# A long convolution between two feed-forward blocks: bin planes turned, second stage widened, constants and residual moved

## The diff under test

- The planes `yh` and the filter's spectrum are turned: the bin is innermost, in runs of 8 (products) or 4 (copies), and the inverse stage's stationary operand is contiguous.
- The second stage takes 256 columns per matmul (real and imaginary part together) with two matrices per bin instead of three; `B` has a third plane, the negated imaginary part, which VectorE writes. Its tiles are four bins wide (two banks), 12 instead of 24.
- ScalarE copies the spectrum straight into two of the three planes, and VectorE multiplies it there; the buffers `X` are gone.
- Of the inverse stage's 16 copies, ScalarE takes 12 and VectorE 4 (8 and 8 before).
- The constants `g` and `f` are loaded in the last down phase of the first feed-forward; the result goes to `s_x2` in four pieces; the first block of the second feed-forward is loaded and normalized ahead of the reload of `wd`.

```diff
@@ -25,7 +25,7 @@
 NGRP = NCH
 NFFT, NS, NR = 12288, 48, 96
 S1E = P // 8
-S2E = NS // 2
+S2E = NS // 4
 I1E = P // 8
 I2E = 16
 WCH = 4
@@ -40,7 +40,7 @@
     c_f = np.concatenate([np.cos(ang), -np.sin(ang)], axis=1)
     g = np.exp(-2j * np.pi * (n1p[:, None, None] * (s[None, :, None] + 0.5) / NFFT
                               + n1p[:, None, None] * n[None, None, :] / P))
-    c_g = np.stack([g.real, g.imag, -g.imag], axis=2)
+    c_g = np.stack([g.real, g.imag], axis=2)
     a = 2 * np.pi * np.outer(n, n) / P
     c_w = np.concatenate([np.cos(a), np.sin(a)], axis=1)
     th = 2 * np.pi * (s[:, None, None] + 0.5) * (n[None, :, None] + 128 * np.arange(64)[None, None, :]) / NFFT
...
@@ -101,18 +101,17 @@
-        self.g = self.at("g_sb", NS * 3 * P, BF16, 17408)
-        self.B = self.at("B", P * NR, BF16, 54464)
+        self.g = self.at("g_sb", NS * 2 * P, BF16, 17408)
+        self.B = self.at("B", P * 3 * NS, BF16, 42176)
-        self.X = [self.at(f"X{i}", 2048, BF16, 107712 + 4096 * i) for i in (0, 1)]
...
@@ -183,12 +184,15 @@
                 g.wait_ge(s["x1_out"], 64 * NBLK)
                 g.wait_ge(s["down"], 8 * NBLK)
             else:
-                g.wait_ge(self.x2_out, 16 * grp)
+                for q in range(4):
+                    g.wait_ge(self.x2_out[q], 16 * grp)
             g.dma_start(out=self.x1[:, :], in_=self.s_x1[grp, :, :, :].rearrange("p j c -> p (j c)")
                         ).then_inc(self.x1_in, 16)
-            g.wait_ge(self.c_x2, I2E * (grp + 1))
-            g.dma_start(out=self.s_x2.rearrange("j p d -> p j d")[:, :, grp * P:(grp + 1) * P],
-                        in_=self.x1.rearrange("p (j c) -> p j c", j=64)).then_inc(self.x2_out, 16)
+            for q in range(4):
+                g.wait_ge(self.c_x2, I2E * grp + 4 * (q + 1))
+                g.dma_start(out=self.s_x2.rearrange("j p d -> p j d")[:, 16 * q:16 * q + 16, grp * P:(grp + 1) * P],
+                            in_=self.x1[:, 16 * q * P:16 * (q + 1) * P].rearrange("p (j c) -> p j c", j=16)
+                            ).then_inc(self.x2_out[q], 16)
 
     def load_x(self, g, i):
         g.dma_start(out=self.xb[i % 2].rearrange("p (j c) -> p j c", j=4),
...
@@ -235,9 +239,17 @@
         s = self.fs[tag]
         f1 = tag == "f1"
         if not f1:
+            sy.wait_ge(self.c_i2, I2E * NGRP)
             self.load_x2(sy, 0)
+            self.transposes(sy, tag, 0)
+            n = NHT * DIM // WCH
+            for q in range(WCH):
+                if q == 3:
+                    for piece in range(4):
+                        sy.wait_ge(self.x2_out[piece], 16 * NGRP)
+                sy.dma_start(out=self.w["d"][:, q * n:(q + 1) * n], in_=self.s_w["d"][:, q * n:(q + 1) * n]
+                             ).then_inc(self.w_back["d"][q], 16)
             self.load_x2(sy, 1)
-            self.transposes(sy, tag, 0)
         for i in range(NBLK):
             if f1 and i:
                 self.store_ln2(sy, i - 1)
@@ -250,6 +262,11 @@
                                      ).then_inc(self.w_dump, 16)
             if i + 1 < NBLK:
                 self.transposes(sy, tag, i + 1)
+            if f1 and i == NBLK - 1:
+                sy.wait_ge(s["up"], NHT * NBLK)
+                sy.wait_ge(self.w_dump, 16 * 3 * WCH)
+                sy.dma_start(out=self.g[:, :], in_=self.c_in["c_g"][:, :]).then_inc(self.c_cst, 16)
+                sy.dma_start(out=self.f[:, :], in_=self.c_in["c_f"][:, :]).then_inc(self.c_cst, 16)
             for k in range(8):
                 m = 8 * i + k
                 if f1 and k % 2 == 1:
...
@@ -281,9 +299,6 @@
 
     def conv_sync(self, sy):
         s = self.fs["f1"]
-        sy.wait_ge(self.w_dump, 16 * 3 * WCH)
-        sy.dma_start(out=self.g[:, :], in_=self.c_in["c_g"][:, :]).then_inc(self.c_cst, 16)
-        sy.dma_start(out=self.f[:, :], in_=self.c_in["c_f"][:, :]).then_inc(self.c_cst, 16)
         for slot in range(3):
             sy.wait_ge(s["o%d" % slot], 16 * ((4 * NBLK - slot + 2) // 3))
         self.load_win(sy, 0)
...
@@ -315,12 +330,6 @@
         for q in range(WCH):
             sy.dma_start(out=self.w["u"][:, q * n:(q + 1) * n], in_=self.s_w["u"][:, q * n:(q + 1) * n]
                          ).then_inc(self.w_back["u"][q], 16)
-        sy.wait_ge(self.c_i2, I2E * NGRP)
-        sy.wait_ge(self.x2_out, 16 * NGRP)
-        for q in range(WCH):
-            sy.dma_start(out=self.w["d"][:, q * n:(q + 1) * n], in_=self.s_w["d"][:, q * n:(q + 1) * n]
-                         ).then_inc(self.w_back["d"][q], 16)
-
     def load_win(self, sy, grp):
         sy.dma_start(out=self.win[:, :], in_=self.s_win[grp, :, :, :].rearrange("p j c -> p (j c)")
                      ).then_inc(self.win_in, 16)
...
@@ -348,8 +357,8 @@
 
     def t_group_tensor(self, t, grp):
         winv = self.twin.rearrange("p (j c) -> p j c", j=64)
-        Bv = self.tB.rearrange("p (k c) -> p k c", c=P)
-        gv = self.tg.rearrange("p (s a q) -> p s a q", s=NS, a=3)
+        Bv = self.tB.rearrange("p (a k c) -> p a k c", a=3, c=P)
+        gv = self.tg.rearrange("p (s a q) -> p s a q", s=NS, a=2)
         t.wait_ge(self.t_in, 32 * (grp + 1))
         for e in range(S1E):
             pb = self.pair[2 + e % 2]
@@ -363,23 +372,20 @@
                                    self.tf[64 * l:64 * l + 32, :], start=True, stop=True,
                                    tile_position=(64 * l, 64 * l))
             ins.then_inc(self.t_s1, 1)
-        t.wait_ge(self.t_s1s, S1E // 2 * (grp + 1))
-        t.wait_ge(self.t_s1v, S1E // 2 * (grp + 1))
         for e in range(S2E):
-            pb = self.pb[e % 4]
             u = S2E * grp + e
-            if u >= 4:
-                t.wait_ge(self.t_s2s if e % 2 == 0 else self.t_s2v, (u - 4) // 2 + 1)
-            self.s2_matmuls(t, pb, gv, Bv, e).then_inc(self.t_s2, 1)
+            if e in (0, 3):
+                t.wait_ge(self.t_neg, 2 * grp + (1 if e == 0 else 2))
+            if u >= 2:
+                t.wait_ge(self.t_s2s if e % 2 == 0 else self.t_s2v, (u - 2) // 2 + 1)
+            self.s2_matmuls(t, self.pair[e % 2], gv, Bv, e).then_inc(self.t_s2, 1)
 
     def s2_matmuls(self, t, pb, gv, Bv, e):
-        for sq in (0, 1):
-            k = 2 * e + sq
-            re, im = pb[:, 256 * sq:256 * sq + 128], pb[:, 256 * sq + 128:256 * sq + 256]
-            t.matmul(re, gv[:, k, 0, :], Bv[:, k, :], start=True, stop=False)
-            t.matmul(re, gv[:, k, 2, :], Bv[:, NS + k, :], start=False, stop=True)
-            t.matmul(im, gv[:, k, 1, :], Bv[:, k, :], start=True, stop=False)
-            ins = t.matmul(im, gv[:, k, 0, :], Bv[:, NS + k, :], start=False, stop=True)
+        for sq in range(4):
+            k = 4 * e + sq
+            o = pb[:, 256 * sq:256 * sq + 256]
+            t.matmul(o, gv[:, k, 0, :], Bv[:, 1:3, k, :], start=True, stop=False)
+            ins = t.matmul(o, gv[:, k, 1, :], Bv[:, 0:2, k, :], start=False, stop=True)
         return ins
 
     def ffn_tensor(self, t, tag):
@@ -398,8 +404,8 @@
             t.wait_ge(self.t_s2s, S2E // 2 * NGRP)
             t.wait_ge(self.t_s2v, S2E // 2 * NGRP)
         else:
-            t.wait_ge(self.c_zs, I1E // 2 * NGRP)
-            t.wait_ge(self.c_zv, I1E // 2 * NGRP)
+            t.wait_ge(self.c_zs, 12 * NGRP)
+            t.wait_ge(self.c_zv, 4 * NGRP)
             t.wait_ge(self.c_x2, I2E * NGRP)
         for i in range(NBLK):
             t.wait_ge(s["tr"], 64 * (i + 1))
@@ -454,31 +460,34 @@
             ins.then_inc(self.c_s1, 1)
 
     def s2_tensor(self, t, grp):
-        Bv = self.B.rearrange("p (k c) -> p k c", c=P)
-        gv = self.g.rearrange("p (s a q) -> p s a q", s=NS, a=3)
-        t.wait_ge(self.c_b, S1E * (grp + 1))
+        Bv = self.B.rearrange("p (a k c) -> p a k c", a=3, c=P)
+        gv = self.g.rearrange("p (s a q) -> p s a q", s=NS, a=2)
         for e in range(S2E):
-            if e >= 4:
-                t.wait_ge(self.c_x, S2E * grp + e - 3)
-            self.s2_matmuls(t, self.pb[e % 4], gv, Bv, e).then_inc(self.c_s2, 1)
+            if e in (0, 3):
+                t.wait_ge(self.c_neg, 2 * grp + (1 if e == 0 else 2))
+            if e >= 2:
+                t.wait_ge(self.c_x, S2E * grp + e - 1)
+            self.s2_matmuls(t, self.pair[e % 2], gv, Bv, e).then_inc(self.c_s2, 1)
 
     def inverse_tensor(self, t, grp):
-        yv = self.yh[:, 0:176 * P].rearrange("p (k c) -> p k c", c=P)
         hv = self.yh[0:NR, 3 * NS * P:].rearrange("p (n q) -> p n q", n=P)
         zv = self.Z.rearrange("p (n c) -> p n c", c=P)
         t.wait_ge(self.c_mul, 6 * (grp + 1))
         for e in range(I1E):
             pb = self.pair[e % 2]
             if e >= 2:
-                t.wait_ge(self.c_zs if e % 2 == 0 else self.c_zv, I1E // 2 * grp + (e - 2) // 2 + 1)
+                if (e - 2) % 4 == 3:
+                    t.wait_ge(self.c_zv, 4 * grp + (e - 1) // 4)
+                else:
+                    t.wait_ge(self.c_zs, 12 * grp + (e - 1) - (e - 1) // 4)
```

(102 more changed lines are left out.)

## What the kernel has to compute

```python
def _ffn(x, w_gate, w_up, w_down):      # weights int32, scaled by 1/127; DIM 1024, HIDDEN 3072
    gate = einsum('bsd,hd->bsh', x, wg)
    up = einsum('bsd,hd->bsh', x, wu)
    return einsum('bsh,dh->bsd', silu(gate) * up, wd)

def _attn(x, t):                        # x (8, 8192, 1024), t (4096, 1024)
    xf = rfft(x, n=8192, axis=1)
    tf = rfft(t, n=8192, axis=0)
    return irfft(xf * tf[None], n=8192, axis=1)

x = x + 0.5 * _ffn(layernorm(x), w_gate, w_up, w_down)
x = x + _attn(layernorm(x), t)
x = x + 0.5 * _ffn(layernorm(x), w_gate, w_up, w_down)
```

## The kernel as it stood

| what | value |
|---|---|
| three runs, median (lowest, highest) | 5185.57 us (5158.49, 5819.47) |
| profiled execution | 5163.94 us; span of the slowest core 5162.3 us |
| PE, DVE, ACT busy | 93%, 32%, 16% of the span |
| granted TensorE clock, mean of the slowest core | 0.937 |
| filter transform | about 0 to 390 us; convolution about 2433 to 3112 us |
| TensorE's wait for the first window load, before the convolution | 45.5 us |
| weight loads of the inverse stage (L477, stride of 128 elements) | 265 ns mean |
| ScalarE copies of 512, 768 and 1024 columns | 599, 804, 1007 ns |
| VectorE products and sums of 1024 and 2048 elements, bf16 in SBUF | 685, 1225 ns |
| VectorE copy of 1024 fp32 columns out of PSUM | 1221 ns |

### One profiled run, no edit

The page is one execution under the profiler, slowest core; times in us unless marked ns, Lnnn a source line. Parts: engine busy times, 40 slices in busy tenths (PEclk is TensorE's granted clock), DMA queues, the critical chain, the costliest instruction groups (busy, mean ns, idle before and its releaser), DMA issues.

```text
span 5162.3 us, 70914 instructions; the slowest of 8 cores (5135.4 to 5162.3 us)
## 1 busy us (share of the span) xinstructions
PE 4802.5 (93%) x28672; PEld 2581.6 (50%) x28672; DVE 1640.0 (32%) x3008; ACT 830.7 (16%) x1313; POOL 53.4 (1%) x64
## 2 busy tenths in 40 slices
PE   4689999999999999996888885999999999999999
PEld 4574444444444444443787772444444444444444
DVE  2343333333333333331555552222222222222221
ACT  1231111111111111111434330111111111111111
POOL 0000000000000000000000000000000000000000
PEclk8669999999999999997787777999999999999999
DMA  7534511111211111113324353111111111111110
GB/s 155 136 101 95 180 35 33 35 37 36 38 36 33 33 33 33 33 25 117 127 83 142 96 171 98 33 33 33 33 33 35 38 37 35 35 35 35 35 35 19
DMA packets 331104, 316.13 MB, mean 61 GB/s; under 512 B 273952, under 2 KB 274080, under 8 KB 323232
## 3 DMA queue, kind: packets, MB, share of 16 engines
q1 hardware_dynamic: 314464, 233.99, 15.4%
q0 software_dynamic: 16320, 77.60, 7.8%
HBM read 194.10 MB, written 127.93 MB: 62 GB/s over the span
## 4 chain that ended last, share of the span: by engine, by line
PE 88%; DMA 5%; DVE 4%; ACT 1%; issue 1%; SPq 0%; DVEq 0%; ACTq 0%; POOLq 0%
PE pair L414 26%; PE pair L433 26%; PE pair L421 26%; PE pair L477 3%; PE pair L478 2%; DMA s_that<-tX 2%; PE pair L362 2%; PE pair L451 1%; DMA T<-s_that 1%; PE pair L493 1%; DVE tB L524 1%; ACT B L524 1%; PE pair L379 1%; DVE pq L645 1%; DMA tf_sb<-c_f 1%
## 5 line engine op out<-in xcount | busy, mean ns | idle before, releaser
L414 PE MATMUL pair<-xnT,wg_sb 128*128 128x512 bf16 x6144 | 1453.0, 379 | 60.7 <-DMA xnT<-ln 58.7
L421 PE MATMUL pair<-xnT,wu_sb 128*128 128x512 bf16 x6144 | 1451.4, 379 | 0.0
L433 PE MATMUL pair<-wd_sb,hid 128*128 128x512 bf16 x6144 | 1331.3, 379 | 0.0
L589 DVE TENSOR_TENSOR hid<-hid,pair 128x512 bf16<-128x512 bf16 x768 | 528.0, 687 | 1703.7 <-PE pair L421 1686.1
L691 ACT ACTIVATE hid<-pair 128x512 bf16<-128x512 f32 x768 | 458.5, 597 | 3507.4 <-PE pair L414 3503.6
L414 PEld LDWEIGHTS pair<-xnT,wg_sb 128*128 128x128 bf16 x6144 | 601.3, 98 | 786.5 <-issue 62.7
L421 PEld LDWEIGHTS pair<-xnT,wu_sb 128*128 128x128 bf16 x6144 | 601.3, 98 | 725.1 <-issue 0.5
L433 PEld LDWEIGHTS pair<-wd_sb,hid 128*128 128x128 bf16 x6144 | 601.2, 98 | 724.9
L619 DVE SCALAR_TENSOR_TENSOR res<-pair,xb 128x512 f32<-128x512 f32 x128 | 88.6, 692 | 576.0 <-PE pair L433 576.0
L477 PE MATMUL pair<-wi_sb,yh 128*128 128x128 bf16 x1024 | 253.3, 294 | 12.1 <-DVE yh L652 12.1
L477 PEld LDWEIGHTS pair<-wi_sb,yh 128*128 128x128 bf16 x1024 | 251.7, 265 | 12.9 <-issue 12.3
(11 more groups left out here) (52 smaller groups left out, 2277.7 us busy)
## 6 DMA issues: line engine op xcount, KB each, us to landing
out<-res SPq DMA_DIRECT2D x128, 256.0 KB, 2.0
s_that<-tX SPq DMA_DIRECT2D x48, 512.0 KB, 3.7
T<-s_that SPq DMA_DIRECT2D x48, 512.0 KB, 5.6
xb<-xw POOLq DMA_DIRECT2D x16, 1024.0 KB, 10.5
s_x<-xb SPq DMA_DIRECT2D x64, 256.0 KB, 2.3
s_win<-lnout SPq DMA_DIRECT2D x64, 256.0 KB, 2.5
x<-s_x POOLq DMA_DIRECT2D x8, 2048.0 KB, 9.7
win<-s_win SPq DMA_DIRECT2D x8, 2048.0 KB, 8.0
```

Source lines behind the costliest of these rows:

```text
L414: ins = t.matmul(pg[q][:, :], wg[:, ht, c, :], xt[:, c, :], start=(c == 0), stop=(c == NCH - 1))
L421: ins = t.matmul(pu[q][:, :], wu[:, ht, c, :], xt[:, c, :], start=(c == 0), stop=(c == NCH - 1))
L433: ins = t.matmul(pd[k % 4][:, :], hid[:, hc, tt * P:(tt + 1) * P], wd[:, hc, dh * 512:(dh + 1) * 512], start=(hc == 0), stop=(hc == NHT - 1))
L589: v.tensor_mul(h, h, self.pb[2 + ht % 2][:, :]).then_inc(s["hid"], 1)
```

## On the chip

Run time went down by 4.0%.

| | before | after |
|---|---|---|
| median of all runs | 5176.86 us (4 runs) | 4963.64 us (4 runs) |
| lowest | 5158.49 us | 4956.19 us |
| profiled execution; span of the slowest core | 5163.94; 5162.3 us | 4963.01; 4961.5 us |
| granted TensorE clock, mean of the slowest core | 0.937 | 0.947 |
| busy PE, DVE, ACT | 93%, 32%, 16% | 94%, 33%, 17% |

The ratio is 0.9595 (95% interval 0.9552 to 0.9638), so the kernel is faster. In some executions the cores of one die are granted a lower clock and take longer; the ratios, and the times and spans quoted for the experiments, come from executions and dies without this.

The account below looks back on a forecast made before the run. The prediction took the convolution's eight rounds as the main target, their inverse stage bound by TensorE. From 5,164 us, gains of 168, 15 and about 26 us, less some 8 for negations, left about 4,965 us, range 4,900 to 5,090.

Parts of the forecast that it names:

- Contiguous weights bring a tile of 16 matmuls to 0.9 us, and copies then set a pace near 1.15 us, 18 to 19 us a group.: Convolution's inverse stage: contiguous weight loads leave ScalarE's copy and handover as pace; 16 tiles take 18 to 19 us, not 32.
- The second stage runs at ScalarE's pace, 14 us, and the products end about when the first stage does.: Convolution's second stage: direct copies into the planes, 12 near 1.15 us, 14 us instead of near 27; products take 30 us.
- A round falls to 62 us.: Convolution: each of its eight rounds, between the same VectorE copy of two neighbours, falls from 83.8 to about 62 us.
- Seven rounds at 22 us and 14 in the last, 168 us together.: Whole convolution: gain of 22 us in each of seven rounds and 14 in the last, 168 us together.
- The first window's wait shrinks by 15 us.: Wait for the convolution's first window: constants loaded earlier shorten it by about 15 us.
- The wait before the second feed-forward shrinks by 26 us.: Before the second feed-forward: residual pieces and the earlier block load cut about 26 of 58.7 us.
- Negations in the filter's transform cost 8 us.: Filter stage: the added negations cost some 8 us.
- The rival, that products on runs of eight elements lose VectorE's rate,: Convolution's products: 7.6 us a chunk, eating most of the round's gain, about 5,095 us; strongest rival, no chance of its own.

## Review

### Why the prediction was right

The forecast was 4,965 us and the measured median is 4963.64. The main cause is the layout of the stationary operand in the convolution's inverse stage. With its turn alone undone, so that its weights are strided again, the kernel's span was 5060.4 us instead of 4961.5: 98.9 of the 200.8 us that the change gained. The granted clock does not explain this, since it was 0.945 in that run against 0.947. The second cause is that the second stage's copies no longer wait for the products: with that one wait put back, the median span of cores 0 to 3 rose from 4951.5 to 5012.1 us, by 60.6 us. The queue orders are worth 28.3 us: with the constants loaded after the first feed-forward again, and the reload of `wd` queued ahead of the second feed-forward's first block, the span was 4989.8 us. These three add to 187.8 of 200.8 us. The rest is 7.0 and 12.4 us by which the first window's wait and the wait before the second feed-forward stayed shorter with the orders put back, less 3.6 us by which the first feed-forward ended later: 203.6 in all, 3 us above the whole. Such a sum takes the parts as independent of each other, which no run shows. The 12 to 4 split of the inverse's copies and the tiles of four bins were not undone by themselves; with the wide matmuls alone split again the time rose by 6.6 us, no more than the executions differ among themselves.

Step by step:

- *Contiguous weights bring a tile of 16 matmuls to 0.9 us, and copies then set a pace near 1.15 us, 18 to 19 us a group.* Right in size, 19.3 us, though the pace is not that of the copies alone. In the changed kernel's inverse stage the TensorE timeline shows matmuls every 0.055 us, 0.89 us a tile, and a wait for a copy after each second tile:

```profile
2479.33 0.22 PE L486 MATMUL pair<-wi_sb,yh 128*128 128x128 bf16 x1 [0.35 <-DVE Z L544]
2479.39 0.22 PE L487 MATMUL pair<-wi_sb,yh 128*128 128x128 bf16 x1
2479.44 0.22 PE L486 MATMUL pair<-wi_sb,yh 128*128 128x128 bf16 x1
...
2481.63 0.22 PE L486 MATMUL pair<-wi_sb,yh 128*128 128x128 bf16 x1 [0.35 <-ACT Z L544]
```

The copies, in turn, wait for TensorE (timelines of ScalarE and of VectorE):

```profile
2480.48 1.92 ACT L544 CAST Z<-pair 96x1024 bf16<-96x1024 f32 x2 [0.40 <-PE pair L487]
2483.69 1.01 ACT L544 CAST Z<-pair 96x1024 bf16<-96x1024 f32 x1 [1.29 <-PE pair L487]
...
2482.79 1.22 DVE L544 CAST Z<-pair 96x1024 bf16<-96x1024 f32 x1 [3.60 <-PE pair L487]
```

Before, the pace was 124 ns a matmul. Sixteen tiles now take 4 x 4.82 = 19.3 us (VectorE's copies, one in four tiles, stood 4.82 us apart), instead of about 31.7 us (253.3 us over 8 groups); the 12.4 us between them are also an eighth of the 98.9 us. The stage has changed its limit, from TensorE to the round trip through its two PSUM buffers: a tile can start only when the copy of the tile two before it is done. So two tiles take one tile's matmuls, its copy and the waits between them: 2.30 us (2479.33 to 2481.63) with a copy of ScalarE in the chain, 2.53 us (to the next such start at 2484.16) with VectorE's of 1.22 us. ScalarE is busy for 3 of 4.82 us, so the copies do not fill the stage either. By this working, an estimate from these rows, faster matmuls would still shorten the round trip; neither that nor a third buffer was run.
- *The second stage runs at ScalarE's pace, 14 us, and the products end about when the first stage does.* Right: 14.1 us, two copies of 1.01 us every 2.28 us, and the products ended 1.2 us before the first stage's last copy. This is why the products, unchanged at 27 us, left the path: they now run under the second and the first stage together.
- *A round falls to 62 us.* Right, 62.1 us.
- *Seven rounds at 22 us and 14 in the last, 168 us together.* Too much. From the first stage's start to the last addition the convolution took 677.9 us before (2433.2 to 3111.1) and 522.4 after (2420.7 to 2943.1), 155.5 less. Eight rounds have six full intervals, each 21.3 us shorter (83.5 to 62.2); the interval to the last group, which has no next first stage, gained 9.0 us, the way in 5.2 and the way out 13.5.
- *The first window's wait shrinks by 15 us.* Right, 16.1 us: 45.5 to 29.4.
- *The wait before the second feed-forward shrinks by 26 us.* Undersized: 58.7 to 25.6, 33.1 us. The wait from VectorE's last addition to the block's arrival fell from 39.6 to 7.0 us. With the queue order put back, 20.7 of the 33.1 us returned, because the block's load stood behind the reload of `wd` again. The other 12.4 us go with what that run left changed: the block's piece of the residual is stored early, and most of the reload does not wait for the store. How they divide was not run.
- *Negations in the filter's transform cost 8 us.* Oversized: the first feed-forward ended 3.6 us later (2387.7 to 2391.3). The negations' own wait grew by 5.9 us, and the transform's wait for its constants at the start shrank by 4.9 us (28.7 to 23.8 us); the remaining 2.6 us were not traced.

So the forecast came out within 2 us because an oversized term (12.5 us too much in the convolution) met others of the opposite sign (7.1, 4.4 and 1.1 us): 168 + 15 + 26 - 8 = 201 was forecast, and 155.5 + 16.1 + 33.1 - 3.6 = 201.1 was measured. The mechanisms were right in the main; that close a hit was partly luck.

*The rival, that products on runs of eight elements lose VectorE's rate,* did not happen: 1225 and 684 ns in runs of eight, 1226 and 685 with the channel innermost, and ScalarE's copy in runs of four took 1013 ns against 1012. The Trainium skill, page "VectorE: DVE Perf Modes", section "What auto-detection actually checks", says that the engine takes its mode of two elements a step if every tensor is 16-bit with a step of one or minus one, and names no run length there; the trace agrees in that runs of eight cost the same as the layout without them.

On the layout the Trainium skill has two statements. The Trainium skill, page "SBUF — State Buffer", section "Door 1: The DMA port swizzle", says that SBUF has lines of 16 bytes and that accesses which cross to a new line each time pay for it; the inverse stage is in line with it, since its weights stood 256 bytes apart and cost 124 ns a matmul against 55. The Trainium skill, page "TensorE: Matmul & The Clock Gate", section "Weight-path perf modes — Fast Weight Load (FWL) and DoubleRow", lets the fast weight load read columns "packed or strided"; here weights 128 elements apart took 265 ns a load against 104, so a stride is at least not free, and the measurement decides. Which of the two mechanisms costs the time, no run here tells.

### What to carry to other kernels

Where each stationary operand is used for only 128 columns, look at the mean of the weight loads: a layout that makes them contiguous cut such a stage from 31.7 to 19.3 us a group here, and the turning could be moved into copies and products that kept their rate on runs of four and eight elements. Then ask what becomes the limit: here it is the round trip of a tile and its copy through two buffers, in which TensorE and ScalarE both wait. Where an engine's copies wait for buffers that a later consumer frees, a destination that needs no freeing takes the consumer off the path, provided that other work can cover it. And count the repeats of a loop's full rounds from the trace, since the first and the last are not full.

### What was not expected of the hardware

In this trace the pace of matmuls with strided weights does not follow TensorE's clock. Windows of the kernel before, in one inverse stage (us, PE busy and matmuls that touch the window, granted clock, DMA share, GB/s):

```profile
2491.40:2493.40 2.00, 2.00 (x17) 0.50 0.66 139
2493.40:2495.40 2.00, 2.00 (x18) 0.50 0.85 344
...
2500.00:2520.00 20.00, 20.00 (x165) 1.00 0.00 1
```

At a granted clock of 0.50, the lower level of 1.2 GHz, the matmuls recorded from 2491.55 to 2495.41 us start 125 ns apart (31 steps in 3.86 us); at 1.00, 2.4 GHz, those from 2499.82 to 2519.97 us start 123 ns apart (164 steps in 20.15 us). With contiguous weights the kernel after shows both levels too, in the same stage:

```profile
2472.00:2475.70 3.70, 3.70 (x38) 0.50 0.91 310
2476.00:2490.00 14.00, 11.62 (x191) 1.00 0.24 99
```

There the matmuls start 107 ns apart in the first window, for example

```profile
2472.90 0.31 PE L487 MATMUL pair<-wi_sb,yh 128*128 128x128 bf16 x1
2473.01 0.31 PE L486 MATMUL pair<-wi_sb,yh 128*128 128x128 bf16 x1
```

and 55 ns apart in the second, as shown above. So the turn gains little at the lower clock and more than halves the cost at the higher one. In these stages both kernels enter the inverse at the lower clock, behind the first stage, where the mean was 0.50 before (2558 to 2575 us) and 0.67 after (2518 to 2535 us), and both reach the higher one inside it. The clock also stayed at 1.00 from 2476 to 2490 us in the kernel after although TensorE waits there for copies, busy for 11.62 of 14.00 us.
